# Expert-block rows: transposed by DMA from SBUF to SBUF instead of on TensorE

## What was changed

The sixteen TensorE transposes of a block, their PSUM tiles and the semaphore `t_T2` go away. SyncE, which has no work after the last store of the attention stage, issues two transposing DMAs per block that read `rowg` and write `hT2` in SBUF, each 128 rows x 1024 features. They wait for the gathered rows and for the first product of the block two before, which read the same `hT2`; the first block's pair also waits for the last layer-norm input to be read and for all sixteen stores of y, the second's for the last output projection. VectorE then scales and shifts `hT2` in place, with eight operations of 128 x 256 where there were sixteen of 128 x 128 out of PSUM, once both transfers of the block have landed. GpSimd's gather of the rows two blocks ahead waits for the transposing DMAs where it waited for the transposes.

```diff
--- before.py
+++ after.py
@@ -190,7 +190,6 @@
         SB = ps("SB", [128, 512], F32)[:, :]
         OB = [ps("O%d" % i, [128, 512], F32)[:, :] for i in range(2)]
         T = ps("T", [128, 1024], BF16)[:, :]
-        Tx = [T, R[2].bitcast(BF16)]
         W2B = [SA, SB, OB[0], OB[1]]
 
 
@@ -215,6 +214,7 @@
         d_w2 = [[sem("d_w2%d%d" % (q, j)) for j in range(4)] for q in range(2)]
         d_w1f = [sem("d_w1f%d" % j) for j in range(4)]
         d_w2f = [sem("d_w2f%d" % j) for j in range(4)]
+        d_tr = [sem("d_tr0"), sem("d_tr1")]
         d_sa = [sem("d_sa0"), sem("d_sa1")]
 
         t_m1 = sem("t_m1")
@@ -241,7 +241,6 @@
         t_Th = sem("t_Th")
         t_rt = sem("t_rt")
         t_rk = sem("t_rk")
-        t_T2 = sem("t_T2")
         t_w1 = sem("t_w1")
         t_w2 = sem("t_w2")
 
@@ -327,6 +326,20 @@
                             sp.wait_ge(v_xn2, i)
                         sp.dma_start(out=xres, in_=x_d[i * 128:(i + 1) * 128, :]).then_inc(d_xr, 16)
 
+                for s in range(NSLOT):
+                    sp.wait_ge(d_row[s % 2], 32 * (s // 2 + 1))
+                    if s >= 2:
+                        sp.wait_ge(t_w1, 8 * (s - 1))
+                    elif s == 0:
+                        sp.wait_ge(v_xn, NCH)
+                        sp.wait_ge(d_yst, 16 * NCH)
+                    else:
+                        sp.wait_ge(t_out, 2 * NCH)
+                    for t in range(2):
+                        sp.dma_start_transpose(
+                            out=hT2[s % 2].rearrange("p (k n) -> p k n", k=8)[:, :, t * 128:(t + 1) * 128],
+                            in_=rowg[s % 2][t][:, 0:1024]).then_inc(d_tr[s % 2], 16)
+
             @block.gpsimd
             def _(g):
                 g.memset(gbc, 0.0).then_inc(p_z, 1)
@@ -436,7 +449,7 @@
                 g.wait_ge(d_dump, 32)
                 for s in range(NSLOT):
                     if s + 2 < NSLOT:
-                        g.wait_ge(t_T2, 2 * s + 2)
+                        g.wait_ge(d_tr[s % 2], 32 * (s // 2 + 1))
                         g.wait_ge(v_meta, s + 1)
                         gather_rows(s + 2)
                         for j in range(4):
@@ -714,20 +727,11 @@
                     pe.matmul(SB, onesf, tmp, start=True, stop=True).then_inc(t_gb, 1)
 
 
-                def slot_transposes(s):
-                    pe.wait_ge(d_row[s % 2], 32 * (s // 2 + 1))
-                    for t in range(2):
-                        if s > 0:
-                            pe.wait_ge(v_hT2, 2 * (s - 1) + t + 1)
-                        transposes(Tx[t], rowg[s % 2][t], 8).then_inc(t_T2, 1)
-
-                pe.wait_ge(v_tab, 1)
-                slot_transposes(0)
                 pe.wait_ge(v_og, 4 * NCH)
                 pe.wait_ge(v_gbc, 4)
                 for s in range(NSLOT):
                     q = s % 2
-                    pe.wait_ge(v_hT2, 2 * s + 2)
+                    pe.wait_ge(v_hT2, s + 1)
                     for fp in range(8):
                         if fp % 2 == 0:
                             if s == 0:
@@ -744,8 +748,6 @@
                                                hT2[q][:, k * 256:(k + 1) * 256],
                                                start=(k == 0), stop=(k == 7))
                         mm.then_inc(t_w1, 1)
-                    if s + 1 < NSLOT:
-                        slot_transposes(s + 1)
                     if s > 0:
                         pe.wait_ge(v_yb, 4 * s)
                     for f in range(16):
@@ -1209,16 +1211,12 @@
                                               scalar2=pad[:, 2 * o + t:2 * o + t + 1],
                                               op0=ALU.mult, op1=ALU.add)
                     mm.then_inc(v_meta, 1)
-                    for t in range(2):
-                        ve.wait_ge(t_T2, 2 * s + t + 1)
-                        if s >= 2:
-                            ve.wait_ge(t_w1, 8 * (s - 1))
-                        for k in range(8):
-                            mm = ve.tensor_scalar(
-                                out=hT2[s % 2][:, k * 256 + t * 128:k * 256 + t * 128 + 128],
-                                in0=Tx[t][:, k * 128:(k + 1) * 128], scalar1=col(32, k), scalar2=col(24, k),
-                                op0=ALU.mult, op1=ALU.add)
-                        mm.then_inc(v_hT2, 1)
+                    ve.wait_ge(d_tr[s % 2], 32 * (s // 2 + 1))
+                    for k in range(8):
+                        blk = hT2[s % 2][:, k * 256:(k + 1) * 256]
+                        mm = ve.tensor_scalar(out=blk, in0=blk, scalar1=col(32, k), scalar2=col(24, k),
+                                              op0=ALU.mult, op1=ALU.add)
+                    mm.then_inc(v_hT2, 1)
 
                 ve.wait_ge(v_gbc, 4)
                 ve.wait_ge(v_tab, 1)
```

## The computation

```python
h = _layernorm(x) * (1 + cb) + sb               # cb, sb: per feature
logits = h @ router_w.T
top_v, top_i = top_k(softmax(logits), 2)        # gates, normalized to sum 1
for e in range(8):                              # w1: 1024 x 2048, w2: 2048 x 1024
    g = gelu(h @ w1r[:, e, :], approximate=False)
    out = out + gate[:, e:e + 1] * (g @ w2r[e])
x = x + gb * out
```

## The kernel as it stood

| | |
|---|---|
| measured | 1668.42 us, median of 3 |
| profiled execution | 1657.67 us, span of the slowest core 1656.1 us |
| busy, share of the span | TensorE 81%, VectorE 38%, GpSimd 28%, ScalarE 27% |
| TensorE busy, 920 to 1000 us | 41.87 of 80 us, granted clock 0.67, DMA share 0.60 |
| TensorE busy, 1000 to 1200 us | 198.37 of 200 us, granted clock 1.00, DMA share 0.50 |
| TensorE busy, 1200 to 1400 us | 198.29 of 200 us, granted clock 1.00, DMA share 0.63 |
| transposes on TensorE, 1000 to 1600 us | 24.94 us busy, 336 of them |
| first and last start of a W1 product on `hT2a` | 967.4 and 1623.7 us |

### Its profile

One profiled execution on the slowest core, in us unless ns is written; L12 is line 12 of the kernel. 1 busy time (PEld: TensorE's weight loads), 2 busy tenths in 40 slices (PEclk: granted clock), 3 DMA queues, 4 the chain that ended last, 5 costly groups with the idle time before them and its releaser, 6 DMA issues.

```text
span 1656.1 us, 25713 instructions; the slowest of 8 cores (1634.0 to 1656.1 us)
## 1 busy us (share of the span) xinstructions
PE 1343.4 (81%) x8907; PEld 778.0 (47%) x8907; DVE 636.4 (38%) x1731; ACT 455.2 (27%) x891; POOL 460.9 (28%) x516
## 2 busy tenths in 40 slices
PE   1338598889888989888772179999999999999995
PEld 1114243444343444334331056667676666767663
DVE  0103356565655566556542332322223223232320
ACT  1114254444453445435430011111111111111110
POOL 4000101222221011222222144445444444534411
PEclk9968798999998999889886579999999999999998
DMA  9998699999998999999899672828288292317213
GB/s 175 173 181 133 103 127 125 136 128 150 138 138 128 128 130 137 145 130 138 126 132 185 124 235 43 263 39 268 38 245 275 40 268 39 53 27 250 57 27 51
DMA packets 59261, 224.76 MB, mean 136 GB/s; under 512 B 25181, under 2 KB 25565, under 8 KB 49152
## 3 DMA queue, kind: packets, MB, share of 16 engines
q0 software_dynamic: 51360, 196.46, 67.5%
q1 hardware_dynamic: 7776, 26.65, 6.3%
HBM read 407.15 MB, written 100.73 MB: 307 GB/s over the span
## 4 chain that ended last, share of the span: by engine, by line
PE 48%; DMA 40%; another core or an unknown queue 3%; DVE 3%; POOL 3%; issue 2%; ACT 0%; DVEq 0%; POOLq 0%; SPq 0%; ACTq 0%
DMA xres<-x 22%; PE R L743 20%; DMA y<-xres 11%; PE O L762 10%; PE SA L762 5%; PE SB L762 5%; PE R L519 4%; DMA xrows<-row,posi 4%; DMA wo<-wmod 2%; POOL xres L380 2%; PE T L513 1%; DMA wo<-WoutT 1%; PE R L513 1%; PE R L526 1%
## 5 line engine op out<-in xcount | busy, mean ns | idle before, releaser
L885 ACT ACTIVATE heT<-R 128x512 bf16<-128x512 f32 x184 | 108.3, 597 | 584.3 <-PE R L743 582.0
L743 PE MATMUL R<-hT2a,wqk 128*128 128x256 bf16 x1536 | 172.2, 275 | 9.3 <-issue 9.3
L519 PE MATMUL R<-wqk,hT 128*128 128x512 bf16 x512 | 143.0, 437 | 32.2 <-DMA wqk<-WqkT 17.4
L743 PEld LDWEIGHTS R<-hT2a,wqk 128*128 128x128 bf16 x1536 | 151.5, 99 | 30.5 <-issue 9.5
L388 POOL DMA_INDIRECT xrows<-row,posi x32 | 32.4, 1014 | 477.5 <-DVE posi L1121 473.1
L743 PE MATMUL R<-hT2b,wg 128*128 128x256 bf16 x1408 | 155.5, 273 | 0.0
L743 PEld LDWEIGHTS R<-hT2b,wg 128*128 128x128 bf16 x1408 | 137.8, 98 | 18.3
L519 PE MATMUL R<-wg,hT 128*128 128x512 bf16 x512 | 119.5, 382 | 18.2 <-DMA wg<-WgT 18.2
L519 PE MATMUL R<-wv,hT 128*128 128x512 bf16 x512 | 120.3, 384 | 15.6 <-DMA wv<-WvT 15.6
L526 PE MATMUL R<-wo,ogT 128*128 128x512 bf16 x512 | 119.5, 388 | 13.1 <-DMA wo<-WoutT 9.8
L762 PE MATMUL O<-wv,heT 128*128 128x512 bf16 x384 | 114.2, 379 | 0.0
(11 more groups left out here) (208 smaller groups left out, 2097.0 us busy)
## 6 DMA issues: line engine op xcount, KB each, us to landing
w1b<-w1t POOLq DMA_DIRECT2D x56, 512.0 KB
w2b<-w2t POOLq DMA_DIRECT2D x56, 512.0 KB
xln<-x SPq DMA_DIRECT2D x16, 512.0 KB, 20.9
xres<-x SPq DMA_DIRECT2D x16, 512.0 KB
y<-xres SPq DMA_DIRECT2D x16, 512.0 KB, 13.1
wo<-wmod POOLq DMA_DIRECT2D x8, 768.0 KB, 85.0
wo<-wmod POOLq DMA_DIRECT2D x8, 512.0 KB, 23.4
wqk<-WqkT POOLq DMA_DIRECT2D x8, 512.0 KB, 45.7
```

The lines of the kernel that those rows point to most:

```text
L519: mm = pe.matmul(bank, hT[:, k * 128:(k + 1) * 128], w[:, k * 2048 + off:k * 2048 + off + 512], start=(k == 0), stop=(k == 7))
L743: mm = pe.matmul(R[fp % 2][:, u * 256:(u + 1) * 256], w1q[q][:, w0:w0 + 128], hT2[q][:, k * 256:(k + 1) * 256], start=(k == 0), stop=(k == 7))
L885: act.activation(out=heT[:, fp * 512:(fp + 1) * 512], in_=R[fp % 2], func=AF.Gelu).then_inc(a_he, 1)
```

## Measured

Run time went up by 3.4%.

The kernel with the change takes 1758.82 us (median of 4 runs, 1715.59 to 1815.47) against 1667.22 us before. The ratio is 1.0336, 95% interval 1.0248 to 1.0424: slower, by about 3.4%. The ratio leaves out runs in which one die of the chip ran at a lower clock, which the medians contain. The profiled execution took 1731.09 us.

A forecast was written before the change was run, and what follows sets the result against it. TensorE was taken as the limit of the expert blocks (busy 198.3 of 200 us). 27 us removed against a start 12 us later gave about 15 us less than 1657.7 profiled and 1668.4 median: about 1645 us, between 1622 and 1690.

The forecast's parts named there:

- The gain: Between a block's first and second product: removing sixteen transposes saves 1.25 us in each of 22 blocks, 27 us.
- Hidden from the second block on: Transposing transfers of later blocks: over 40 us between buffer release and next use, so they should cost nothing.
- Block 0: First expert block: nothing hides its transfers; 20 us to landing plus 2 us of VectorE, first product 12 us later.
- The rival named: Expert blocks: transposing transfers starve weight gathers, about 5 us wait each, about 1770 us; slower by over 2%: 0.25.

## Looking back

### Why the prediction was wrong

The prediction set 27 us of transposes removed against a first block that starts 12 us later and came to about 15 us less, 1645 us. The ratio of 1.0336 is about 56 us more.

**The gain was real, but priced a third too high.** The prediction took 1.25 us per block for the sixteen transposes, 27 us in all, from one block of core 3, which was the slowest core before. That block was not typical: on that core the gap between the first transpose and the second product varied from 0.89 to 1.60 us, and on core 7 it was 0.9 us in all 22 blocks. With plain copies in pieces of 2 KB in place of the transposes the blocks fell from 680.6 to 660.1 us, 20.5 us, or 0.93 us for each of 22 blocks.

**"Hidden from the second block on" failed.** The prediction left the transfers of all blocks but the first out of the sum, because a transfer has over 40 us between the release of its buffer and the next use. Where the expert stays the same, that holds: a pair landed in 3.8 us. Where it changes, the transfers stand beside 8 MB of weight gathers and land after 16 to 40 us (medians of a pair on cores 0 and 3; single transfers up to 51 us). On core 0 TensorE then waited 12.4, 2.5, 15.7 and 4.1 us for the rows of four later blocks. Timeline of core 0 after at the first of these, SyncE's queue, VectorE and TensorE:

```profile
1095.85 21.04 SPq L339 DMA_TRANSPOSE hT2b<-rg  x2
```

```profile
1138.12 0.16 DVE L1205 TENSOR_TENSOR geq<-rg,es 128x1 f32<-128x1 f32 x1 [28.58 <-DMA y<-yb,sidx]
...
1144.26 2.14 DVE L1217 TENSOR_SCALAR hT2b<-hT2b,modc 128x256 bf16<-128x256 bf16 x8 [4.79 <-DMA hT2b<-rg]
```

```profile
1146.76 1.65 PE L747 MATMUL R<-hT2b,wg 128*128 128x256 bf16 x7 [12.41 <-DVE hT2b L1217]
```

The pair was issued at 1095.85 us, TensorE ran out of work at 1134.35 us, and VectorE had the rows at 1144.26 us. Two transfers are late here. VectorE waits 28.6 us for a scatter into y that stands behind the weights in their own queue, and 4.8 us more for the transposing transfer issued at 1095.85 us; in another block of this core the two waits were 18.8 and 17.9 us, and at the other two stalls VectorE waited for the scatter alone, 29.3 and 25.1 us. The kernel before had the scatter's wait too, up to 23.1 us on this core, with almost no idle TensorE, and so has the kernel with 2 KB copies (up to 21.9 us). My reading is that the late transfer, and the scatter that it shares the engines with, together use up that slack; which of the two ends last differs from block to block. These stalls also cost clock: TensorE's granted clock was 0.50, the lower of the two levels, from 1138 to 1148 us, where it had been 1.00 until TensorE fell idle, and the 128 matmuls of the first product behind each of the four stalls took 15.6 to 16.2 us instead of 14.1.

**Block 0 was named but priced by bytes.** The estimate was 20 us to landing, from plain transfers of 512 KB that took 13.1 to 20.9 us. Its pair took about 40 us on core 7, and over the eight cores the first product came 41.8 us after the row gather instead of 14.3: 27.5 us lost where 12 had been allowed.

**The rival named was slower for another reason.** The prediction's way to a slower kernel, 1770 us, had the transposing transfers starve the weight gathers, so that each block waits about 5 us. The weights moved, 4.91 MB in 16 us (307 GB/s) beside the transposing transfers, and TensorE's later waits on core 0 were 34.7 us for rows and 2.9 us for something that the profile does not name. It was the small transfers that starved. That the measured median of 1758.82 us lies near 1770 is luck.

The main cause of the measured slowdown: a transposing transfer of 256 KB is 1056 packets of about 250 bytes, and while weight gathers are queued the DMA engines send as many packets of one queue as of the other (696 against 693 in 16 us), so a pair that takes 3.8 us alone takes 16 to 40 us beside the weights. Plain copies of the same bytes in pieces of 256 bytes were slower than the kernel before as well (ratio 1.0107); in pieces of 2 KB they were faster (0.9878), and in 256-byte pieces without weights too (0.9817). The Trainium skill, "DMA: Bandwidth & Descriptors", section "Queues, rings and completion order", says that each engine goes round its queues and drains one packet before it switches. The packet counts here agree with equal turns; whether the page's packet is what the profile counts as one, no run shows.

The sum, from the medians over the cores: 20.5 us gained in the blocks; against it 27.5 us at the start, and 33.7 us of stalls in later blocks (693.8 us, less the 660.1 us with 2 KB copies). That is 41 us net. Another 10.4 us lie ahead of the first row gather, where the change has no part; their cause is open. The measured 56 us are more, because the slowest core makes the time: core 7, slowest in the profile after, lost more than the median core (48.0 us to its first product, 719.0 us of blocks).

What stays open: the transposing transfers cost more than plain copies of the same size, 1.0336 against 1.0107, with intervals that do not meet. In the medians that is 5.5 us at the start and 13.6 us in the blocks, so the copies in 256-byte pieces bear out 42 of the 61 us lost and not the rest. The trace shows a likely place for the rest. Of the 48,576 packets that a core sends for its transposing transfers, 493 to 1922 took over 200 ns each, typically about 340 ns, where the usual one took 18 ns; with plain copies in 256-byte pieces at most 8 of a core did. Cores 6 and 7, which ended last, had the most (1922 and 1815). DMA of core 0 after, 1154 to 1166 us, with few weights left, shows such a stretch: packets, MB, share of 16 engines.

```profile
q1 hardware_dynamic: 700, 0.17, 133.4%
q0 software_dynamic: 50, 0.31, 10.3%
```

That is 366 ns for each of the 700 packets (133.4% of 16 engines in 12 us). So the transposing transfers have slow stretches that the copies have not, beside the equal turns of the two queues; what makes these packets slow, no run shows.

### What to carry to other kernels

Before moving work to DMA, count the packets of the new transfer and those that will stand beside it, not only the bytes: here a transfer of many small packets lasted until the large packets of the other queue were nearly through. Read its latency at the worst place, where the large transfers run, and look for a first use that has nothing to hide behind. And take the price of what is removed from several blocks and cores: the slowest core can be the odd one.

### What the runs showed of the hardware beyond this

The transposing transfers of blocks 0 and 1 stayed slow on core 7 after the weights were through. DMA of core 7 after, 998 to 1008 us:

```profile
q1 hardware_dynamic: 1273, 0.32, 134.0%
q0 software_dynamic: 59, 0.39, 9.4%
```

That is 32 GB/s with the other queue nearly empty, where a pair alone moved its 0.52 MB within 7 us. These are the slow packets named above.

VectorE's in-place operation on 128 x 256 bf16 in SBUF took 0.34 us, as long as the one on 128 x 128 from PSUM before (0.33 us): half the operations, half the time.

In a kernel with plain copies in 256-byte pieces whose weight gathers wait for the copies to land (ratio 1.0505), cores 4 to 7 had ScalarE waiting 117 to 274 us in all for something the profile gives to no engine of the core. Row of the waits of core 7: engine and line, waited for, us in total, times, longest.

```profile
ACT heT L890 <- remote: 234.5, 24, 21.6
```

On cores 0 to 3 there is none of it in the blocks, and what it is stays open. The kernel after has 38 us of it on each of cores 6 and 7, its two slowest, but TensorE there waited only 2.7 and 4.5 us for ScalarE.
